# Two graph layers over eight batches: the first layer norm taken as one group, the last attention as one sweep

## The diff under test

In front of round 0, the statistics of all sixteen tiles go into one set of small tiles (in `go`, not yet in use), followed by one Ln, one Exp, one chain of five VectorE operations, and then sixteen Relu activations; the search for the neighbours of tile 0 comes after the chain of five instead of in the middle of the pairs.

In the drain, the sixteen items are made once, each over all 2048 target rows. Their products go into eight banks: `ps_av` as before, and `ps_c`, `ps_t` and `ps_l`, which layer 0 no longer uses. The first half is closed after the eighth product of the last item. The second half's residual and result lie in `ad[0]` and `ad[1]`; its Gelu takes three activations and its addition is one operation.

```diff
+        bn6_first = go[:, 0, 0:6 * TILES].rearrange("p (t s) -> p t s", s=6)
+        mv_first = go[:, 1, 0:2 * TILES].rearrange("p (t s) -> p t s", s=2)
+        lt_first = go[:, 2, 0:2 * TILES].rearrange("p (s t) -> p s t", s=2)
+        ln_first, rs0_first, rs_first, nmr_first = [go[:, 3 + n, 0:TILES] for n in range(4)]
+
+        xo_last = ad[0][:, :].bitcast(fp32).rearrange("p (k c) -> p k c", c=C)
+        go_last = ad[1][:, :].bitcast(fp32).rearrange("p (k c) -> p k c", c=C)
...
-                for t in range(TILES):
+                for t in range(TILES // 2 if drain else TILES):
...
+                            if drain:
+                                sp.wait_ge(S["signed"], NB * TILES)
+                                sp.dma_start(xo_last, x1_dram[(b - 1) * N + HALF:b * N, :]
+                                             .rearrange("(k p) c -> p k c", p=P)).then_inc(xo_last_in, 16)
...
-            store_out(NB - 1, 1, 2 * NB - 1)
+            store_out(NB - 1, 0, 2 * NB - 2)
+            sp.wait_ge(S["res_ready"], 2 * NB)
+            sp.dma_start(out_rows[(NB - 1) * N + HALF:NB * N, :].rearrange("(k p) c -> p k c", p=P), go_last
+                         ).then_inc(S["out_stored"], 16)
...
+            def first_norms():
+
+                act.wait_ge(S["stats_ready"], PAIRS)
+                nc.scalar.activation(ln_first[:, :], mv_first[:, :, 1], ACT.Ln, bias=EPS).then_inc(S["ln_ready"], PAIRS)
+                act.wait_ge(S["ln_ready"], PAIRS)
+                nc.scalar.activation(rs0_first[:, :], ln_first[:, :], ACT.Exp, scale=-0.5).then_inc(S["rs0_ready"], PAIRS)
+                act.wait_ge(S["norm_ready"], PAIRS)
+                for m in range(PAIRS):
+                    for k in range(2):
+                        row = first_rows(m)[:, k, :]
+                        ins = nc.scalar.activation(row, row, ACT.Relu, bias=nmr_first[:, 2 * m + k:2 * m + k + 1],
+                                                   scale=rs_first[:, 2 * m + k:2 * m + k + 1])
+                    ins.then_inc(S["hn_ready"], 1)
...
-            for m in range(PAIRS):
-                u = m % 2
-                act.wait_ge(first_in[m], 16)
-                root(m, u, slice(0, 2))
-                norm_pair(m, u, first_rows(m))
+            first_norms()
...
+            def flush_last():
+
+                act.wait_ge(S["sweep_done"], 2 * NB)
+                for k0, k1, accumulators in ((0, 4, ps_c), (4, 6, ps_t), (6, 8, ps_l)):
+                    ins = nc.scalar.activation(go_last[:, k0:k1, :], accumulators[:, :].rearrange("p (k c) -> p k c", c=C),
+                                               ACT.Gelu)
+                ins.then_inc(S["gelu_done"], 1)
...
-            step(NB + 1, 0, 0, 0, n=False, a=False, l=False, new=False, old=True, fl=None, drain=True)
-            flush(2 * NB - 1)
+            step(NB, PAIRS // 2, 0, PAIRS, n=False, a=False, l=False, new=False, old=True, fl=None, drain=True)
+            flush(2 * NB - 2)
+            flush_last()
...
+            def first_statistics(o):
+
+                for m in range(PAIRS):
+                    dve.wait_ge(first_in[m], 16)
+                    for k in range(2):
+                        n = o.mark(V.bn_stats(bn6_first[:, 2 * m + k, :], first_rows(m)[:, k, :]))
+                dve.wait_ge(order, n)
+                for m in range(TILES):
+                    ins = V.bn_aggr(mv_first[:, m, :], bn6_first[:, m, :])
+                ins.then_inc(S["stats_ready"], PAIRS)
+
+            def first_normaliser(o):
+
+                mean, var = mv_first[:, :, 0], mv_first[:, :, 1]
+                dve.wait_ge(S["rs0_ready"], PAIRS)
+                n = o.mark(V.tensor_tensor(lt_first[:, 0, :], rs0_first[:, :], rs0_first[:, :], ALU.mult))
+                dve.wait_ge(order, n)
+                n = o.mark(V.scalar_tensor_tensor(out=lt_first[:, 1, :], in0=var, scalar=EPS, in1=lt_first[:, 0, :],
+                                                  op0=ALU.add, op1=ALU.mult))
+                dve.wait_ge(order, n)
+                n = o.mark(V.tensor_scalar(lt_first[:, 0, :], lt_first[:, 1, :], -0.5, 1.5, ALU.mult, ALU.add))
+                dve.wait_ge(order, n)
+                n = o.mark(V.tensor_tensor(rs_first[:, :], rs0_first[:, :], lt_first[:, 0, :], ALU.mult))
+                dve.wait_ge(order, n)
+                V.scalar_tensor_tensor(out=nmr_first[:, :], in0=mean, scalar=-1.0, in1=rs_first[:, :],
+                                       op0=ALU.mult, op1=ALU.mult).then_inc(S["norm_ready"], PAIRS)
...
-                if m >= 1:
-                    normaliser(o, m - 1, 1 - u, slice(0, 2))
-                if m == 2:
-
-                    read_words(o, 0)
-                    search(o, 0, 0, True, False)
-                    search(o, 0, 0, False, True)
-            normaliser(o, PAIRS - 1, 1, slice(0, 2))
+            first_statistics(o)
+            first_normaliser(o)
+            read_words(o, 0)
+            search(o, 0, 0, True, False)
+            search(o, 0, 0, False, True)
...
+            def flush_last(o):
+                dve.wait_ge(S["gelu_done"], 2 * NB)
+                dve.wait_ge(xo_last_in, 16)
+                dve.wait_ge(order, o.n)
+                V.tensor_tensor(go_last, go_last, xo_last, ALU.add).then_inc(S["res_ready"], 1)
...
+            flush(o, 2 * NB - 2)
+            flush_last(o)
...
-            def av(i, jj, u, drain):
+            def av(i, jj, u, drain, whole=False, close=False):
 
                 pe.wait_ge(S["exp_ready"], i + 1)
                 pe.wait_ge(S["hz_ready"], i + 1)
-                for k in range(8):
-                    ins = T.matmul(ps_av[:, k * C:(k + 1) * C], lk_of(jj, u, drain)[:, k * P:(k + 1) * P], hz[jj][:, :],
+                for k in range(TILES if whole else PAIRS):
+                    ins = T.matmul(accumulator(k), lk_of(jj, u, drain)[:, k * P:(k + 1) * P], hz[jj][:, :],
                                    start=False, stop=False)
+                    if close and k == PAIRS - 1:
+                        close_sweep()
                 ins.then_inc(S["av_done"], 1)
+
+            def accumulator(k):
+
+                if k < 8:
+                    return ps_av[:, k * C:(k + 1) * C]
+                if k < 12:
+                    return ps_c[:, (k - 8) * C:(k - 7) * C]
+                if k < 14:
+                    return ps_t[:, (k - 12) * C:(k - 11) * C]
+                return ps_l[:, (k - 14) * C:(k - 13) * C]
+
+            def last_banks():
+
+                return ps_c[:, 0:512], ps_c[:, 512:1024], ps_t[:, :], ps_l[:, :]
+
+            def open_last():
+
+                pe.wait_ge(S["words_read"], NB * TILES)
+                pe.wait_ge(S["edges_ready"], NB * TILES)
+                pe.wait_ge(S["h_saved"], NB * TILES)
+                for bank in last_banks():
+                    T.matmul(bank, zeros[0:1, 0:P], zeros[0:1, :], start=True, stop=False)
+
+            def close_last():
+
+                for bank in last_banks():
+                    ins = T.matmul(bank, zeros[0:1, 0:P], zeros[0:1, :], start=False, stop=True)
+                ins.then_inc(S["sweep_done"], 1)
...
+                    if drain:
+                        open_last()
                 if old:
-                    av(it - 2, 0, 1 - u, drain)
+                    av(it - 2, 0, 1 - u, drain, whole=drain and t > 0)
...
-                if old:
+                if old and drain and t:
+                    av(it - 1, 1, 1 - u, drain, whole=True, close=t == 8)
+                    if t == 8:
+                        close_last()
+                elif old:
```

More of the change, by code:

```diff
@@ L174, in graph_layers @@
         adj_in = [sem(f"adj_in{u}") for u in range(2)]
+        xo_last_in = sem("xo_last_in")
         first_in = [sem(f"first_in{m}") for m in range(PAIRS)]
@@ L319, in round_ @@
             def round_(b, tb, first=False, last=False, drain=False):
-                for t in range(TILES):
+                for t in range(TILES // 2 if drain else TILES):
                     step(b, tb, t, n=0 <= t - N_FIRST < PAIRS and not last and not drain, a=not drain and not (last and t >= 10),
-                         l=not drain, e=(not first or t == 15) and not (drain and t == 15),
+                         l=not drain, e=(not first or t == 15) and not (drain and t == 7),
                          w=not first and not (b == 1 and t == 0), last=last)
@@ L524, in pair @@
                              l=not drain, new=not first, old=not first and not (one and t == 0), fl=fl, drain=drain)
-                for i in range(PAIRS):
+                for i in range(PAIRS // 2 if drain else PAIRS):
                     pair(i, 2 * i)
@@ L546, in end_order @@
                 dve.sem_clear(order)
-            def statistics(o, src, slot, u, ready=None):
-                n = o.mark(V.bn_stats(bn6[:, slot, :], src))
-                dve.wait_ge(order, n)
[L552 to L556, removed]
+            def first_statistics(o):
```

(11 more changed lines are left out.)

## What the kernel has to compute

```python
# layer 0
h = jnp.maximum(_layernorm(x, axis=-1), 0.0)
vals, idx = jax.lax.top_k(jnp.where(A != 0, -jnp.arange(N), -inf), 25)
agg = jax.vmap(lambda x, i: x[i])(X, idx).max(axis=2)      # invalid entries -inf
x = x + relu(jnp.concatenate([h, agg], axis=-1) @ W + b)
# layer 1
h = jnp.maximum(_layernorm(x, axis=-1), 0.0) @ W
e = jax.nn.leaky_relu((h @ a1)[:, :, None] + (h @ a2)[:, None, :], negative_slope=0.4)
att = jax.nn.softmax(jnp.where(adj > 0, e, -1e20), axis=1)
x = x + jax.nn.gelu(jnp.einsum('bij,bjo->bio', att, h), approximate=False)
```

## Where the time went without the edit

| | |
|---|---|
| median of 3 runs | 4416.74 us (4406.73 to 4417.03) |
| the profiled execution | 4413.37 us, span 4411.6 us |
| PE busy | 2662.0 us (60%) |
| VectorE (DVE) busy | 3669.9 us (83%) |
| ScalarE (ACT) busy | 2347.7 us (53%) |
| GpSimd (POOL) busy | 3166.6 us (72%) |
| chain that ended last | POOL 48%, issue 17%, DVE 14%, PE 5%, DMA 3% |
| mean granted TensorE clock | 0.722 |

### Its profile

The page is one execution under the profiler, slowest core; times in us unless marked ns, Lnnn a source line. Parts: engine busy times, 40 slices in busy tenths (PEclk is TensorE's granted clock), DMA queues, the critical chain, the costliest instruction groups (busy, mean ns, idle before and its releaser), DMA issues.

```text
span 4411.6 us, 44559 instructions
## 1 busy us (share of the span) xinstructions
PE 2662.0 (60%) x13568; PEld 2016.4 (46%) x13568; DVE 3669.9 (83%) x7819; ACT 2347.7 (53%) x2505; POOL 3166.6 (72%) x3205
## 2 busy tenths in 40 slices
PE   2343446656666566665666656665566666766668
PEld 1222335444444444444544545444445454544456
DVE  5566679978998789988899878997799888997786
ACT  3222346654665446654566545664466545664377
POOL 4777777777777777777777777777777777777700
PEclk9655557777776777777767777777776777677779
DMA  5555555566555655566565665556655665554522
GB/s 189 154 162 176 181 166 190 173 199 189 175 187 179 210 183 172 171 199 197 168 198 177 191 192 182 187 179 199 188 174 185 192 199 174 174 192 153 151 64 67
DMA packets 397909, 776.26 MB, mean 176 GB/s; under 512 B 64739, under 2 KB 245862, under 8 KB 381286
## 3 DMA queue, kind: packets, MB, share of 16 engines
q0 software_dynamic: 153600, 419.64, 31.3%
q1 hardware_dynamic: 244070, 353.77, 24.5%
HBM read 689.26 MB, written 83.89 MB: 175 GB/s over the span
## 4 chain that ended last, share of the span: by engine, by line
POOL 48%; issue 17%; DVE 14%; PE 5%; DMA 3%; ACT 1%; POOLq 0%; DVEq 0%; ACTq 0%
POOL gb L360 48%; DVE hl L641 4%; DMA gb<-h_table,idx 3%; DVE gb L641 3%; PE ps_l L916 2%; PE ps_av L888 2%; DVE val L705 1%; DVE lk L728 1%; DVE cand L613 1%; DVE top L610 1%; PE ps_t L911 1%; PE ps_l L917 1%; DVE top L622 1%; DVE wt L616 1%; ACT hcat L473 0%
## 5 line engine op out<-in xcount | busy, mean ns | idle before, releaser
L360 POOL DMA_INDIRECT gb<-h_table,idx x3200 | 3165.9, 989 | 1033.6 <-issue 963.7
L888 PE MATMUL ps_av<-hz,lk 128*128 128x256 f32 x3840 | 1183.2, 476 | 263.2 <-DVE hz L739 263.0
L888 PEld LDWEIGHTS ps_av<-hz,lk 128*128 128x128 f32 x3840 | 923.6, 247 | 516.5 <-issue 337.4
L641 DVE TENSOR_REDUCE hl<-gb 128x256 f32<-128x3328 f32 x128 | 742.1, 5798 | 343.3 <-DMA gb<-h_table,idx 343.3
L641 DVE TENSOR_REDUCE gb<-gb 128x256 f32<-128x3328 f32 x128 | 751.2, 5868 | 16.4 <-DMA gb<-h_table,idx 16.3
L911 PE MATMUL ps_t<-cf,hl 128*128 128x128 f32 x512 | 113.7, 363 | 693.5 <-DVE hl L641 693.5
L432 ACT ACTIVATE lk<-val,s2p 128x2048 f32<-128x2048 f32 (+1 forms) x240 | 379.4, 1581 | 237.2 <-PE ps_av L888 237.2
L916 PE MATMUL ps_l<-w,hcat 128*128 128x256 f32 x1024 | 442.6, 607 | 86.4 <-ACT hcat L473 86.4
L728 DVE SCALAR_TENSOR_TENSOR lk<-val,lk 128x512 f32<-128x512 f32 x720 | 455.1, 686 | 10.8 <-ACT lk L432 10.8
L376 ACT ACTIVATE sg<-ps_c 128x2048 bf16<-128x2048 bf16 x128 | 240.2, 1876 | 388.8 <-PE ps_c L868 349.9
L425 ACT ACTIVATE nbt<-edge 128x2048 bf16<-128x2048 uint8 (+1 forms) x240 | 356.3, 1485 | 134.0 <-DVE m_p L705 101.3
(11 more groups left out here) (96 smaller groups left out, 3865.7 us busy)
## 6 DMA issues: line engine op xcount, KB each, us to landing
ad<-in_adj SPq DMA_DIRECT2D x128, 1024.0 KB
edge<-edges_t SPq DMA_DIRECT2D x128, 512.0 KB
gb<-h_table,idx POOLq DMA_INDIRECT x3200
edges_t<-stage SPq DMA_DIRECT2D x32, 1024.0 KB, 6.3
xl<-in_x SPq DMA_DIRECT2D x128, 128.0 KB
hl<-h_table SPq DMA_DIRECT2D x128, 128.0 KB
x_rows<-x SPq DMA_DIRECT2D x128, 128.0 KB
xo<-x_rows SPq DMA_DIRECT2D x16, 1024.0 KB
```

Source lines behind the costliest of these rows:

```text
L360: pool.indirect_dma_start(gb[c][:, s + (c > 0), :], None, table[tb], bass.IndirectOffsetOnAxis(idx[u][:, k:k + 1], 0)).then_inc(gathered[c ...
L641: V.tensor_reduce(dst, gb[c][:, :, :].rearrange("p k c -> p c k"), AX.X, ALU.max).then_inc(maxed[c], 1)
L888: ins = T.matmul(ps_av[:, k * C:(k + 1) * C], lk_of(jj, u, drain)[:, k * P:(k + 1) * P], hz[jj][:, :], start=False, stop=False)
```

## A guess before measuring

GpSimd's gathers were taken to carry the body and TensorE the one-sweep drain; 21 us at the start plus 34 net at the end made 55 off 4416.7, so 4362 us. The range covered a partly absorbed start and a lower TensorE clock share.

## On the chip

Faster: a run takes 1.3% less time than it did.

The kernel after takes 4355.07 us (median, 4350.39 to 4358.85), the kernel before in the same comparison 4411.9 us (4406.73 to 4417.03): 56.8 us less, ratio 0.9872 with a 95% interval of 0.9858 to 0.9886. The profiled execution took 4350.39 us with a span of 4348.6 us, 63.0 us under the span of before.

The account below looks back on a forecast made before the run.

Parts of the forecast that it names:

- The start: Before the first gather: grouped norm and search behind the normaliser let it issue at about 31.5 us, 21 to 22 us earlier.
- That the start reaches the end: Body: GpSimd's gathers carry it, so the start's 21 to 22 us should reach the end almost whole.
- The sweep: Drain: 512 matmuls, each item made once, TensorE unbroken for 116 us at 7.25 us an item, ending 37 us earlier.
- The clock: Drain, strongest way to the other side: dense TensorE granted 0.50, matmuls about 220 us, kernel about 4465 us; no chance given.
- The tail: After the last product: 2 to 3 us longer, as two Gelu tables and one undivided addition follow each other.

Follow-up runs that it names:

- the version that goes further: Kernel after with reordered drain, last bank groups finished piecewise: 4349.18 us, ratio 0.9843; also without ScalarE's copy of h: 4343.94 us, ratio 0.9833, to kernel before.

## Afterwards

### Why the prediction was right

The change made the kernel 56.8 us faster (4411.9 to 4355.07 us) where 55 us were forecast. Its main causes, by the traces: the first gather issues 21.2 us earlier, and the products of the last batch's attention take 114.0 us instead of 153.8, since every item is made once and TensorE runs without a gap. Of these 39.8 us, 25.4 are TensorE's idle time and 14.4 its busy time.

**The start (forecast 21 to 22 us).** The first gather started at 53.14 us before. The forecast added one Ln, one Exp, five small VectorE operations and eight pairs of Relus at 1.09 us behind ScalarE's first mask, plus the store: gather at about 31.5 us. It came at 31.91 us. The mask ended 1.2 us later than before (19.17 us against 17.98) and the unbroken Relus took 7.97 us instead of 8.7. Two runs show that it took the group and the new place of the search together: with the search alone moved behind the eight pairs, the gather started at 51.09 us, and with the group but the search ahead of its normaliser at 39.57 us.

**That the start reaches the end.** The forecast let the shift pass whole, since GpSimd's gathers carry the body. The body, from the first gather to the last, took 4146.67 us before and 4145.05 after. With the first gather alone held back to 53.23 us, and everything else 21 us early, the kernel was only 35.8 us under the kernel before, about what the new drain brings alone. The grouped start alone gave 24.7 us, the one-sweep drain alone 38.5 us.

**The sweep (forecast 37 us, 39.8 in the traces).** The argument was that two sweeps leave TensorE idle while ScalarE and VectorE make the first sweep's exponentials, and that one sweep lays all of TensorE's work beside them. The trace bears it out: TensorE was idle for 25.4 of 153.8 us before and for none of 114 after. With half of the drain's products left out, the time from the last gather to the end got only 20.9 us shorter, with ScalarE at 40.00 and VectorE at 39.44 of 40 us; 14 added ScalarE passes of 1.9 us cost 7.7 us and the next 14 cost 23.2. So TensorE is the limit of the one sweep, at 6.9 us an item against 5.7 for the others. With four more banks but still two sweeps nothing was gained (ratio 1.0, interval 0.9991 to 1.0009): the saving does not lie in the Gelu between the sweeps. The price of a product instruction, taken as 0.2265 us from the second sweep of before, was a little too high: at full rate it was 6.91 / 32 = 0.216 us, and since the first item was slow in both, the sweep took 114.0 us, with a close of 1.0 us in it, where 116 were forecast. The forecast told only of idle time. That TensorE's own work also got shorter, by 14.4 us of busy time of which some 12 are the same products at a granted 0.98 instead of 0.92, it had in its end times without naming it.

**The clock.** The strongest way to a slower kernel was a dense TensorE stretch at a granted 0.50, 1.2 GHz, as from 200 to 270 us before. The opposite came: from 4250 to 4300 us TensorE was busy for 50.00 of 50 us at a granted 1.00, 2.4 GHz, where the kernel before had 36.49 us of busy time at 0.91. The slow stretch it was borrowed from had TensorE busy for only 29.81 of 70 us. The Trainium skill, page "TensorE: Matmul & The Clock Gate", section "What's actually happening", says that the slow level is the default and activity lifts it; by that rule, the trace agrees.

**The tail (forecast 2 to 3 us longer).** This term was wrong: it is not longer, 10.2 us from the last product to the end against 10.3. The forecast counted two Gelu tables and one undivided addition behind one another on the path. Both loads of a table, 1.28 us each, ran while TensorE still worked on the second half and were over at 4339.22 us, just before the last bank was closed, and the undivided addition took 2.29 us where the four pieces before took 2.50. The Trainium skill, page "ScalarE: Activation LUTs", section "What ACT_TABLE_LOAD costs", gives 1283 ns for a load, with which the trace agrees, and about 1380 ns more for a drain at each switch. The trace does not show that second part: the load ahead of the first Gelu of the drain began 0.02 us after ScalarE's work before it, at 4217.63 us, ended at 4218.91 us, and the Gelu began at 4218.92.

**What the sum owed to.** That the sum came within 2 us of the medians is in part luck. In the one profiled pair the difference was 63.0 us: 21.2 at the start, 1.6 in the body and 40.2 at the end, where 21 and 34 were forecast; the end was under-priced by 6 us, half in the sweep and half in the tail. The medians say 56.8 us, and a second comparison 53.2. The body scatters by up to 20 us from one execution to another, which no term covered and only the range could.

### What to carry to other kernels

Where one engine's chain carries the body of a kernel, look at what its first and last instruction wait for: time taken off ahead of the first one reached the end whole (24.7 us in the time for a gather 21.6 us earlier, with the start changed alone, within the scatter), and a head start of the other engines was worth nothing that could be told. In a drain, buffers that the body has left free can turn two passes into one; price that by the engine that then sets the pace and by how much room the next one has, which was 1.2 us an item here. Pauses of the limiting engine can cost more than their length: here some 12 of 39.8 us were busy time that went away with them. And close, finish and store the last result in pieces as they fill, as the version that goes further does: that brought the time from the last product to the end from 10.2 to 4.2 us.

### What the runs showed of the hardware that was not expected

- The body is the same code in all these kernels and took from 4138.6 to 4158.3 us in their traces. It lies in the gathers' own time on GpSimd: 3159.1 us busy for 3200 gathers in the trace with the shortest body and 3180.1 us in that with the longest, 21.0 us for 19.7 us of body, while the pauses between them are 964 to 965 us in both. In all fourteen traces the body is 978 to 982 us longer than the gathers' busy time. What makes the gathers themselves slower or faster stays open.
- Pauses cost TensorE more than their own length. In the timeline, sixteen product instructions take 3.62 us in the unbroken sweep. In the kernel with half the products, where TensorE paused 1.6 to 2.4 us between most items and was granted 0.91, they took 3.69 us for most items and 5.38 us for four of them. The first sweep of the kernel before has the same pattern, with four items of 5.26 to 5.38 us. One line of the kernel after, and then two of the kernel with half the products:

```profile
4233.45 3.62 PE L936 MATMUL ps_av<-hz,gb 128*128 128x256 f32 x16
```

```profile
4257.80 3.69 PE L936 MATMUL ps_av<-hz,lk 128*128 128x256 f32 x16 [1.62 <-DVE hz L780]
4263.84 5.38 PE L936 MATMUL ps_av<-hz,lk 128*128 128x256 f32 x16 [2.35 <-DVE hz L780]
```

- Freeing TensorE from one wait (the Gelu between the two sweeps, with four more banks) gave it another of 3.64 us, since VectorE's residual addition of 2.50 us stood ahead of the operand that TensorE needed next.
